# Eight images through a diffusion layer and a deformable convolution: one image's first layer at a time, or the halves of two at once

**Profiler page.** How to read it: one execution, slowest core, us unless ns; L and a number is a source line. 1 busy time by engine, 2 the same in 40 slices (tenths; PEclk the granted TensorE clock), 3 DMA queues, 4 the chain that set the end, 5 groups by cost and what they waited for, 6 DMA issues and landing times.

```text
span 1194.4 us, 10571 instructions
## 1 busy us (share of the span) xinstructions
PE 809.5 (68%) x4112; PEld 624.6 (52%) x4112; DVE 528.7 (44%) x772; ACT 209.7 (18%) x403; POOL 547.9 (46%) x589
## 2 busy tenths in 40 slices
PE   6775569665896568757686568964687576875545
PEld 4435445454655455555454546554555564555544
DVE  4553157433463427532475325634275323753221
ACT  2203120122102220022201121012300222011000
POOL 1001776047730677017750477306771177603774
PEclk9895779877998689978899778986899778996667
DMA  5333333123312333023320233122330233303332
GB/s 181 125 124 96 106 106 97 32 68 105 110 49 41 93 109 105 20 56 105 110 88 18 76 106 110 54 41 85 109 106 24 53 106 110 93 8 80 109 109 68
DMA packets 61522, 101.27 MB, mean 85 GB/s; under 512 B 12248, under 2 KB 41632, under 8 KB 61472
## 3 DMA queue, kind: packets, MB, share of 16 engines
q0 software_dynamic: 27648, 75.53, 21.6%
q1 hardware_dynamic: 33824, 25.06, 8.1%
HBM read 79.76 MB, written 20.78 MB: 84 GB/s over the span
## 4 chain that ended last, share of the span: by engine, by line
PE 56%; DVE 19%; SPq 7%; POOL 6%; issue 5%; DMA 3%; ACT 3%; POOLq 0%; DVEq 0%
PE banks L693 38%; PE banks L696 18%; DVE weighted L528 9%; POOL pixels L342 6%; SPq L288 5%; DMA table<-corner_w 2%; DVE prod L462 1%; SPq L264 1%; DVE xn L377 1%; ACT L659 1%; ACT gates L653 1%; DVE xT L410 1%; SPq L303 1%; DMA table<-xn 1%; DMA pixels<-table,index 0%
## 5 line engine op out<-in xcount | busy, mean ns | idle before, releaser
L342 POOL DMA_INDIRECT pixels<-table,index x576 | 544.7, 946 | 631.7 <-issue 520.0
L696 PE MATMUL banks<-const,weighted 128*128 128x128 f32 x1280 | 239.7, 370 | 263.6 <-DVE weighted L528 263.6
L696 PEld LDWEIGHTS banks<-const,weighted 128*128 128x128 f32 x1280 | 221.3, 197 | 280.8 <-DVE weighted L528 261.8
L693 PE MATMUL banks<-prod,const 128*128 128x448 f32 (+2 forms) x720 | 209.2, 442 | 28.9 <-DVE prod L462 28.9
L528 DVE TENSOR_TENSOR weighted<-pixels,banks 128x2304 f32<-128x2304 f32 x64 | 163.2, 2550 | 78.7 <-DMA pixels<-table,index 60.5
L693 PEld LDWEIGHTS banks<-prod,const 128*128 128x128 f32 x720 | 109.8, 193 | 111.4 <-issue 111.4
L631 ACT ACTIVATE sampled_T<-banks 128x512 f32<-128x512 f32 (+1 forms) x128 | 53.2, 436 | 566.4 <-PE banks L696 566.0
L462 DVE TENSOR_TENSOR prod<-coef,banks 128x1024 f32<-128x1024 f32 x80 | 93.9, 1215 | 59.4 <-PE banks L693 59.4
L693 PE MATMUL banks<-conv_w,xT 128*128 128x384 f32 (+1 forms) x384 | 86.6, 382 | 0.0
L693 PEld LDWEIGHTS banks<-filt,sampled_T 128*128 128x128 f32 x640 | 84.6, 208 | 0.0
L693 PE MATMUL banks<-filt,sampled_T 128*128 128x64 f32 x640 | 83.1, 280 | 0.0
(11 more groups left out here) (99 smaller groups left out, 572.0 us busy)
## 6 DMA issues: line engine op xcount, KB each, us to landing
table<-corner_w SPq DMA_DIRECT2D x8, 1225.0 KB
pixels<-table,index POOLq DMA_INDIRECT x576, 2.7
table<-xn SPq DMA_DIRECT2D x48, 128.0 KB, 2.9
table<-xn SPq DMA_DIRECT2D x16, 144.0 KB, 2.4
x<-x_in SPq DMA_DIRECT2D x32, 64.0 KB, 2.0
out_dram<-x SPq DMA_DIRECT2D x64, 32.0 KB
const<-const_in SPq DMA_DIRECT2D x1, 768.0 KB, 5.7
bn<-bn_in SPq DMA_DIRECT2D x1, 384.0 KB, 4.4
```

The source lines that it names most:

```text
L342: pool.indirect_dma_start(out=pixels[:, col % NB, k, :], out_offset=None, in_=table, in_offset=bass.IndirectOffsetOnAxis(ap=index[:, at:at ...
L693: return pe.matmul(dst, lhsT, rhs, start=start, stop=stop, skip_group_check=True)
L696: return pe.matmul(dst, data, moved, start=start, stop=stop, is_transpose=True, skip_group_check=True)
```

**Timings so far.**

| | before |
|---|---|
| median of 3 runs (lowest, highest) | 1199.11 us (1197.85, 1200.32) |
| the profiled execution: its time, its span | 1196.25 us, 1194.4 us |
| granted TensorE clock, mean (share of full) | 0.83 |
| TensorE matmul busy (PE), weight load (PEld) | 809.5 us (68%), 624.6 us (52%) |
| VectorE (DVE), ScalarE (ACT), GpSimd (POOL) busy | 528.7, 209.7, 547.9 us |
| matmuls | 4112 |
| indirect gathers (L342) | 576, 946 ns each |
| bytes moved by DMA | 101.27 MB |

**Task.**

```python
# layer 0
g, g1 = relu(bn(dwconv(h, wg))), relu(bn(dwconv(h, wg1)))
gy, gx = sobel(h)
Dx, Dy = 1 / (gy * gy / 4 + 1), 1 / (gx * gx / 4 + 1)
ux = 0.5 * (roll(g, 1, 2) - roll(g, -1, 2)); vy = 0.5 * (roll(g1, 1, 3) - roll(g1, -1, 3))
... # E, D, c0 and the four cm/cp from these, elementwise
for _ in range(5):
    prev = h
    h = D * (c0 * h0 - 2 * E * h + cm_x * roll(h, 1, 2) + cp_x * roll(h, -1, 2)
             + cm_y * roll(h, 1, 3) + cp_y * roll(h, -1, 3)) + D * 0.4 * fsrc
    h0 = prev
out = relu(bn(h))
# layer 1: deformable 3 x 3 convolution
wi = conv3x3(x, w_offset) + b_offset            # 27 channels: 18 offsets, 9 masks
# each of 9 taps reads 4 neighbouring pixels at py, px, weighted bilinearly, 0 outside the image
sampled = (v00*(1-dy)*(1-dx) + v01*(1-dy)*dx + v10*dy*(1-dx) + v11*dy*dx) * sigmoid(m)
out = einsum('bkcp,fck->bfp', sampled, filt)
```

**Modification.** Each engine gets an order of its own, made of smaller pieces. In one phase an engine handles the columns of image u (`@`), the steps, norm and offsets of image u + 1 (`+1`) and the norm, gradients, convolutions and coefficients of image u + 2 (`+2`). The transposed columns use one PSUM bank in place of two, the pixels six buffers in place of seven, and four further banks are assigned anew (`FILLS`). Table clearing is reduced to the two entry rows above and below each image's and the first and last entry column. The diffusion's starting value is put into its bank by TensorE (`init`), no longer by a copy on ScalarE. Tables of activation functions are loaded only where the next function differs.

```diff
-NB = 7
+NB = 6
...
-ORDER = [(0, piece) for part in BESIDE for piece in part.split()]
-for u in range(UNITS):
-    for w in range(WS):
-        if u + 1 < UNITS:
-            ORDER += [(u + 1, piece) for piece in BESIDE[w].split()]
-        ORDER.append((u, f"column-{w}"))
...
+DVE_PHASE = """
+seed0+1 px0+1 mult@-1 py0+1 prod0+1 seed1+1 px1+1 add@-1 py1+1 mult@0 prod1+1 mean1+2 seed2+1 px2+1 py2+1
+var1+2 prod2+1 mult@1 scale1+2 seed3+1 px3+1 edges1+2 py3+1 prod3+1 seed4+1 mult@2 px4+1 py4+1 prod4+1
+mult@3 final1+1 den+2 final2+1 mean2+1 diff+2 mult@4 var2+1 scale2+1 mult@5 add@0 gate+2 edges2+1 coef+2
+coef0+2 mult@6 samp1+1 samp2+1"""
+ACT_PHASE = """
+dcopy+1 gate0+1 copy1@-5 root2+0 gate1+1 haloc+0 pcopy+1 copy0@-4 main2+0 copy1@-4 edgec+1 copy0@-3 sig+0
+copy1@-3 copy0@-2 copy1@-2 copy0@-1 copy1@-1 squares1+2 copy0@0 copy1@0 root1+2 copy0@1 main1+2 gxs+2
+copy1@1 copy0@2 copy1@2 gys+2 log+2 copy0@3 exp+2 squares2+1"""
+PE_PHASE = """
+stx0+1 filt@-2 flip0@-1 sty0+1 flip1@-1 sto0+1 filt@-1 stx1+1 sum1+2 sty1+1 flip0@0 sto1+1 flip1@0 sq1+2
+stx2+1 filt@0 sty2+1 sto2+1 flip0@1 turn+2 gx+2 stx3+1 flip1@1 sty3+1 filt@1 sto3+1 flip0@2 stx4+1 flip1@2
+sty4+1 filt@2 sto4+1 gy+2 shift+1 flip0@3 sum2+1 conv0+2 sq2+1 flip1@3 conv1+2 halo+1 filt@3 flip0@4 turn2+1
+flip1@4 own+2 off+1 edge+2 filt@4 flip0@5 flip1@5 init+2 filt@5 flip0@6 flip1@6"""
+def in_order(phase):
+    pieces = []
+    for u in range(-2, UNITS + 1):
+        for token in phase.split():
+            name, _, k = token.partition("+")
+            if k:
+                n, count = u + int(k), UNITS
+            else:
+                name, _, i = token.partition("@")
+                per_image = GROUPS_U if name == "add" else WS
+                n, count = u * per_image + int(i), UNITS * per_image
+            if 0 <= n < count:
+                pieces.append((name, n))
+    return pieces
...
-        turned = banks[:, 4:6, :]
+        turned = banks[:, 4, :]
...
             for b in range(B):
-                sp.dma_start(table[b * TY * TX:(b + 1) * TY * TX, :].rearrange("(y x) e -> y x e", y=TY),
-                             corner_w[0:TY, :, :, :].rearrange("p t w k -> p (t w k)")[:, 0:ENTRY]
-                             .unsqueeze(1).to_broadcast([TY, TX, ENTRY])).then_inc(s_cleared, 16)
-            sp.wait_ge(s_cleared, 16 * B)
+                for edge_rows in (slice(0, LO), slice(TY - 2, TY)):
+                    sp.dma_start(table_y[b, edge_rows, :, :].rearrange("y x e -> x y e"),
+                                 zeros.to_broadcast([TX, 2, ENTRY])).then_inc(s_cleared, 16)
+                sp.dma_start(table_y[b, inner, 0:TX:TX - 1, :],
+                             zeros[0:TY - LO - 2, :, :].to_broadcast([TY - LO - 2, 2, ENTRY])).then_inc(s_cleared, 16)
...
+            def flips(col, r):
+                if r == 0:
+                    pe.wait_ge(s_weighted, col + 1)
+                if col or r:
+                    pe.wait_ge(s_sT, col * len(PARTS) + r)
```

More of the change, by code:

```diff
@@ L61 @@
[L61 to L73, removed]
@@ new lines @@
+DVE_ORDER, ACT_ORDER, PE_ORDER = in_order(DVE_PHASE), in_order(ACT_PHASE), in_order(PE_PHASE)
+FILLS = {"sum1": [("sum1", 0, "dve", "mean1")],
+         "sq1": [("sq1", 1, "dve", "var1")],
+         "turn": [("main1", 5, "act", "main1"), ("edges1", 0, "dve", "edges1")],
+         "gx": [("gx", 1, None, "")],
+         "gy": [("gy", 0, None, "")],
+         "conv0": [("conv0", 5, "act", "gate0")],
+         "conv1": [("conv1", 5, "act", "gate1")],
+         "own": [("own", 1, "dve", "coef0")],
+         "edge": [("edge", 5, "act", "edgec")],
+         "sum2": [("sum2", 3, "dve", "mean2")],
+         "sq2": [("sq2", 2, "dve", "var2")],
+         "halo": [("halo", 3, "act", "haloc")],
+         "turn2": [("main2", 2, "act", "main2"), ("edges2", 3, "dve", "edges2")],
+         "off": [("off", 3, "act", "sig")]}
@@ L78 @@
+PLAN = [(u,) + fill for name, u in PE_ORDER for fill in FILLS.get(name, [])]
+AT = {fill[:2]: n for n, fill in enumerate(PLAN)}
 EMPTIED = {}
-for engine in ("act", "dve"):
-    mine = sorted((WHEN[f[0], f[5]], n) for n, f in enumerate(PLAN) if f[4] == engine)
+for engine, order in (("act", ACT_ORDER), ("dve", DVE_ORDER)):
+    when = {piece: n for n, piece in enumerate(order)}
+    mine = sorted((when[f[4], f[0]], n) for n, f in enumerate(PLAN) if f[3] == engine)
     for count, (_, n) in enumerate(mine):
-        EMPTIED[PLAN[n][:3]] = (engine, count + 1)
+        EMPTIED[PLAN[n][:2]] = (engine, count + 1)
@@ L215, in wc, with bank, full, emptied @@
             return a.rearrange("p (w c) -> p w c", c=C)
[L217 to L224, removed]
-            return {"act": s_act, "dve": s_dve}[engine], count
+        def bank(u, what):
+            return banks[:, PLAN[AT[u, what]][2], :]
+        def full(u, what):
+            return AT[u, what] + 1
+        def emptied(u, what):
+            engine, count = EMPTIED[u, what]
+            return {"act": s_act, "dve": s_dve}[engine], count
+        def turned_free(engine, u, what):
+            if what[-1] == "2" and u + 1 < UNITS:
+                engine.wait_ge(s_full, full(u + 1, "conv1"))
+            if what[-1] == "1" and u >= 2:
+                engine.wait_ge(s_full, full(u - 2, "off"))
         def per_group(a, cols):
@@ L361, in group_sum, with scaled_before, centre @@
                 dve.wait_ge(*emptied(u, what))
-            def centre(u):
+            def scaled_before(which, u):
+                order = [p for p in DVE_ORDER if p[0] in ("scale1", "scale2")]
+                mine = order.index((f"scale{which}", u))
+                if mine:
+                    name, v = order[mine - 1]
+                    dve.wait_ge({"scale1": s_xn, "scale2": s_xn2}[name], v + 1)
+            def centre(u, which):
+                scaled_before(which, u)
+                group_sum(u, f"sum{which}", mean_ps)
                 dve.tensor_tensor(grouped(xc[:, :]), grouped(x1[u][:, :]), per_group(mean_ps, WS), ALU.subtract)\
-                   .then_inc(s_centred, 1)
+                   .then_inc(s_centred[which - 1], 1)
             def variance(u, which):
-                group_sum(u, f"square{which}", gvar[:, :])
+                group_sum(u, f"sq{which}", gvar[:, :])
                 seq(dve.tensor_scalar(gve[:, :], gvar[:, :], GN_EPS, None, ALU.add))
             def scale(u, which, dst):
-                dve.wait_ge(s_sd, 2 * u + which)
+                dve.wait_ge(s_sd[which - 1], u + 1)
                 seq(dve.reciprocal(grstd[:, :], grstd[:, :]))
@@ L405, in turned_edges @@
             def turned_edges(u, what):
-                dve.wait_ge(s_full, full(u, what, 1))
-                if u == 0 and what == "turn":
+                dve.wait_ge(s_full, full(u, what))
+                if u == 0 and what == "edges1":
                     dve.wait_ge(s_setup, 1)
+                turned_free(dve, u, what)
                 for dh in range(3):
-                    ins = dve.tensor_copy(*shifted_rows(rows(xT[:, dh, EDGE_T]), rows(bank(u, what, 1)[:, EDGE]), dh))
+                    ins = dve.tensor_copy(*shifted_rows(rows(xT[:, dh, EDGE_T]), rows(bank(u, what)[:, EDGE]), dh))
                 ins.then_inc(s_dve, 1)
@@ L450, in step @@
                     dve.wait_ge(s_init, u + 1)
[L451 removed]
+                    dve.wait_ge(s_gated, u + 1)
+                    if u:
+                        dve.wait_ge(*emptied(u - 1, "main2"))
                 else:
@@ L515, in add_group, with multiply @@
                 dve.tensor_tensor(here, out_ps[big % 2], here, ALU.add).then_inc(s_x2, 1)
-            def column(u, w):
-                col = u * WS + w
+            def multiply(col):
+                u, w = divmod(col, WS)
                 big, j = divmod(col, COLS)
@@ L530, in column @@
                                   weights.unsqueeze(3).to_broadcast([P, K2, 4, C]), ALU.mult).then_inc(s_weighted, 1)
-                if j == 1 and big:
-                    add_group(big - 1)
-            def piece(u, name, i):
-                if name in ("sum1", "sum2"):
-                    group_sum(u, name, mean_ps)
-                elif name in ("centre1", "centre2"):
-                    centre(u)
-                elif name == "square1":
-                    variance(u, 1)
-                elif name == "square2":
-                    variance(u, 2)
-                elif name == "scale1":
-                    scale(u, 1, grouped(xn[:, :])).then_inc(s_xn, 1)
-                elif name == "turn":
-                    turned_edges(u, "turn")
-                    if u == 0:
-                        parameters()
+            for name, n in DVE_ORDER:
+                if name == "mean1":
+                    centre(n, 1)
+                    if n == 0:
+                        bn_variance()
+                elif name == "mean2":
+                    centre(n, 2)
+                elif name == "var1":
+                    if n == 0:
+                        bn_parameters()
```

(224 more changed lines are left out.)

277 lines of the change are left out of this document (136 added, 141 removed).

**Predicted.** An image was bounded by 90 us of gathers and about 92 to 98 us of TensorE, plus 5 to 10 us of waits. First gather, images and tail summed as 122 + 7 x 102 + 104 = 940 us, between 900 and 1015.

**Effect.**

| | before | after |
|---|---|---|
| median (lowest, highest) of 8 runs | 1199.2 us (1196.33, 1200.32) | 861.5 us (859.35, 862.75) |
| profiled execution's span | 1194.4 us | 857.7 us |
| mean granted TensorE clock | 0.83 | 0.925 |
| TensorE matmul busy | 809.5 us | 740.2 us |
| VectorE, ScalarE, GpSimd busy | 528.7, 209.7, 547.9 us | 527.4, 203.9, 549.5 us |

A forecast was written before the change was run, and what follows sets the result against it.

The forecast's parts named there:

- the mechanism: TensorE and GpSimd each wait in turn; transposes, filter matmuls and the next but one image's first half go into those gaps.
- First gather at about 122 us: Start of the run: image 0's first gather, at 115.4 us before, was put at about 122 us.
- The smaller clearing: Start of the run: clearing less of the table was put at 7 us gained, as image 0's index comes only at 107.99 us.
- the first half of image 1 beside image 0's steps: Start of the run: this added work was put at some 15 us against the gain from clearing less.
- A tail of 104 us: End of the run: the time after the last image's first gather stays 1194.4 - 1090.5 = 104 us.
- 102 us per image: Steady part: an image, 139.3 us before, was put at 102 us, from gathers, TensorE's work and remaining waits.
- TensorE's work: Per image in the steady part: about 92 to 98 us, the lower figure if the clock rises with less idling.
- The waits that remain: Per image: fixed orders and the single bank for transposes were to leave 5 to 10 us of waits.
- VectorE's product in every diffusion step: Kernel before: TensorE was said to stand still for this 1.23 us product after 6.08 us of matmuls, in every step.
- The danger that the prediction named: Steps and gathered columns wait for each other in series, over 139 us per image, about 1250 us; chance of slower 0.03.

The follow-up runs named there:

- common order, weighting shifted: Against the kernel with two images and one common order of whole pieces: VectorE's weighting placed ahead of its slot's piece for seven of eight columns; 1246.37 us.

**Why the prediction was right on the direction and wrong on the size.**

The direction, the mechanism (waits of TensorE and GpSimd filled with other work) and two of three terms of the sum held. The prediction added a first gather at 122 us, seven images at 102 us and a tail of 104 us to 940 us, at best 900; 861.5 us were measured. The step that failed is the cost of an image.

- *First gather at about 122 us.* It was at 121.3 us, against 115.4 us before. The smaller clearing was priced at 7 us less and the first half of image 1 beside image 0's steps at 15 us more. The kernel with own orders and one image in work, which has the smaller clearing and no such half beside it, had its first gather at 109.1 us: 6.3 us earlier than before and 12.2 us earlier than after. That fits both prices, though its orders differ in more. In the new order the smaller clearing by itself is worth nothing: with the whole table cleared again the first gather was at 121.9 us and the time 861.2 us, as image 0's index, at about 120 us, comes after the clearing anyway.
- *A tail of 104 us*, from the last image's first gather to the end. It was 857.7 - 753.05 = 104.6 us.
- *102 us per image.* This is the term that was mis-sized: 90.3 us were measured, and 7 x 11.7 = 82 us is the whole miss (940 against a span of 857.7 us). It stood on two numbers. TensorE's work was put at 92 to 98 us; it was 86.5 us. The 97.8 us that an image had taken it before had been measured at a granted clock of 0.85; the stretches after show 0.98 to 1.00. An estimate from the rows of before by the clock alone, 97.8 x 0.85 = 83 us, would have been nearer. The waits that remain were put at 5 to 10 us on top; TensorE is idle for 3.8 us of an image, and since the gathers' 90 us is longer than TensorE's own pace, its waits do not add. With a third of the gathers left out an image cost 87.9 us, so that is what TensorE takes with this order, 2.4 us under the gathers. The larger of two floors should have been taken, not one of them plus a margin.

One reading behind it was off as well, without harm to the sum: the prediction had TensorE stand still for VectorE's product in every diffusion step. Before, it did so in two of five steps, 2.8 us per image; the large wait was the one for a column's weighting, 30 us per image.

The main cause of the measured outcome: in the kernel before, GpSimd stood still for 50 us in each image, since the next image's index was written only every 139.9 us, with its first gather 0.7 us behind it; after, the index comes every 90 us or so, a few us ahead of its use, and the 576 gathers run back to back at 1.25 us each, 720.6 us from the first to the last of 857.7. What brings the index early is that TensorE's idle time fell from 42 to 3.8 us per image, and that with the higher clock its matmul time fell from 97.8 to 86.5 us. Of the 42 us, 30 were waits for VectorE's weighting of the column.

Neither of the change's two ideas, two images in work at once and an order of small pieces for each engine, does this alone. One common order of whole pieces with two images in work took 1357.6 us, 13% slower than before: the weighting stood behind another piece that waited for TensorE, so the engines took turns, with a wait for the single transpose bank on top, and a clock of 0.77. Own orders with one image in work took 1110.6 us (129.3 us per image); the waits left there fit a chain within one image with holes that its own columns do not fill, but other orders of one image were not tried. Both together, but TensorE in whole pieces, took 915.2 us (100.3 us per image). Splitting TensorE's pieces gives the last 10 us, 7.6 of them waits for the copies out of the single transpose bank. That the common order with two images is even slower than the kernel before, by 24 us per image, isn't split up: it has one transpose bank and another sequence of pieces, and 19.5 of the 24 us are TensorE's longer busy time at the lower clock; which of its waits lowered the clock was not tried.

The danger that the prediction named, engines whose fixed orders make them wait for each other in turn at over 139 us per image, is real, as the common order with its 163.9 us shows, only not in the order that the change chose.

**What to carry to other kernels.**

Overlap took two things at once here: independent work (here a second image), and an order on each engine in which what feeds another engine stands ahead of what waits for it. Check each engine's list by asking what the item just before a hand-over waits for. When a change fills the idle time of TensorE, size its work by the granted clock of a busy stretch, not by the one it has now; and when two floors lie close together (90.3 us of gathers, 87.9 us of matmuls), forecast the higher one, not one of them with a margin. Making a start-up step shorter is worth only the time by which it ends after the next thing that is waited for.

**What the hardware showed that was not expected.**

Nearly the same matmuls per image, 514 before and 516 in the others, kept TensorE busy for 85.7 to 117.3 us. The table puts steady images side by side (busy time and clock from the stages of each kernel):

| kernel | us per image | TensorE busy | granted clock | mean ns of a transpose |
|---|---|---|---|---|
| after, six taps gathered | 87.9 | 85.7 | 1.00 | 275 |
| after | 90.3 | 86.5 | 0.98 to 1.00 | 275 |
| TensorE in whole pieces | 100.3 | 89.9 | 0.97 to 0.98 | 276 |
| one image, own orders | 129.3 | 100.7 | 0.84 to 0.88 | 321 |
| before | 139.9 | 97.8 | 0.85 | 362 |
| common order, weighting shifted | 146.8 | 107.7 | 0.81 | 303 |
| common order | 163.9 | 117.3 | 0.77 | 397 |

Most of the spread in busy time is the clock: busy time times granted clock is 83 to 90 us in all seven rows. A wait thus costs more than its own length. The clock has two levels, 1.2 and 2.4 GHz, and 0.77 is a mean of both over the stretch. The Trainium skill, page "TensorE: Matmul & The Clock Gate", section "HAM oscillation — how this bites in real kernels", describes a matmul kernel that falls back to the lower level in the DMA waits between its groups of matmuls. Here the waits are mostly for VectorE and ScalarE, and the ends of the table agree, with 46.6 us of waits per image at 0.77 and 2.2 us at 1.00. A longer total wait doesn't order it fully, though: before and the kernel with one image have 42 and 29 us of waits and nearly the same clock.

The gathers kept 1.25 us from start to start, before, where the slices of the page full of gathers show some 105 to 110 GB/s of DMA traffic, and after, where such slices go up to 164 GB/s, while the profile gives each gather 0.95 us. The Trainium skill, page "Perfetto Trace Analysis", section "DMA Instruction — SWDGE (GPSIMD)", says that such a span covers only the making of the descriptors and not the transfer; the trace agrees in so far as data lands 2.7 us after issue. The pace that sets the time here is the 1.25 us from start to start, not the span.
